# Graph network kernel: block sums fetched in loops of four, gate products beside them, tables by tile inside the passes, early weights, block numbers a step ahead

**Profiler page.** The page is one execution under the profiler, slowest core; times in us unless marked ns, Lnnn a source line. Parts: engine busy times, 40 slices in busy tenths (PEclk is TensorE's granted clock), DMA queues, the critical chain, the costliest instruction groups (busy, mean ns, idle before and its releaser), DMA issues. The chain is left out here.

```text
span 20020.7 us, 252360 instructions
## 1 busy us (share of the span) xinstructions
PE 11112.2 (56%) x70286; PEld 9134.4 (46%) x70286; DVE 11894.4 (59%) x34275; ACT 4013.6 (20%) x6961; POOL 13576.9 (68%) x13658
## 2 busy tenths in 40 slices
PE   2222054799955555555537745555233348888464
PEld 2111044444435555555523435555233348887464
DVE  6555676555545555555535557777444448887675
ACT  0000075455520000000017740000000000000684
POOL 4777375477757777777727757777677757777673
PEclk7565598899977777777758877777555569999776
DMA  1000243456578888888839989999111111111774
GB/s 27 3 3 3 63 148 124 169 231 232 229 199 257 258 257 258 257 258 258 258 80 285 284 245 318 318 318 306 37 28 28 28 27 33 33 33 30 192 194 96
DMA packets 2286148, 3204.98 MB, mean 160 GB/s; under 512 B 1386086, under 2 KB 1758374, under 8 KB 2260582
## 3 DMA queue, kind: packets, MB, share of 16 engines
q0 software_dynamic: 625184, 1570.57, 27.4%
q1 hardware_dynamic: 1322374, 1308.53, 20.9%
q10 hardware_dynamic: 338496, 324.83, 5.0%
HBM read 1854.66 MB, written 1348.07 MB: 160 GB/s over the span
## 5 line engine op out<-in xcount | busy, mean ns | idle before, releaser
L1092 PE MATMUL c_sums<-c_rows,c_onehot 128*128 128x128 f32 x23296 | 3523.2, 326 | 3002.5 <-DVEq L1067 3002.5
L1092 PEld LDWEIGHTS c_sums<-c_rows,c_onehot 128*128 128x128 f32 x23296 | 3463.4, 242 | 3062.9 <-DVEq L1067 2317.3
L1288 DVE TENSOR_TENSOR c_rows<-c_rows,c_weights 128x256 f32<-128x256 f32 x3328 | 1121.1, 415 | 1654.5 <-DMA c_rows<-z_even,c_recs 1654.5
L555 POOL DMA_INDIRECT rec_dst<-sbp_step_rec,sbp_row x1568 | 1501.2, 957 | 861.8 <-issue 483.2
L1036 POOL DMA_INDIRECT c_rows<-z_conv,c_recs x1664 | 1582.1, 951 | 627.5 <-issue 489.1
L1713 POOL DMA_INDIRECT mx_rows<-q_table,mx_recs x1664 | 1578.6, 949 | 621.7 <-issue 479.3
L1036 POOL DMA_INDIRECT c_rows<-z_odd,c_recs x1664 | 1573.4, 946 | 610.5 <-issue 506.6
L555 POOL DMA_INDIRECT rec_src<-sap_step_rec,sap_row x1568 | 1501.2, 957 | 715.7 <-issue 495.6
L1036 POOL DMA_INDIRECT p_rows<-h_table,p_recs x1664 | 1577.0, 948 | 563.8 <-issue 506.8
L1036 POOL DMA_INDIRECT c_rows<-z_even,c_recs x1664 | 1582.2, 951 | 506.8 <-issue 506.8
L1763 PEld LDWEIGHTS mx_s<-ident,mx_rows 128*128 128x128 f32 x13312 | 1749.9, 191 | 60.2
(11 more groups left out here) (445 smaller groups left out, 20461.1 us busy)
## 6 DMA issues: line engine op xcount, KB each, us to landing
z_conv<-mv_z SPq DMA_DIRECT2D x260, 960.0 KB
z_even<-sbp_product SPq DMA_DIRECT2D x294, 800.0 KB
z_odd<-sbp_product SPq DMA_DIRECT2D x196, 1200.0 KB
sums_pairs<-c_carried ACTq DMA_DIRECT2D x416, 512.0 KB, 4.7
sums_att<-at_carried SPq DMA_DIRECT2D x208, 528.0 KB, 2.9
sums_knots<-kn_carried SPq DMA_DIRECT2D x208, 504.0 KB, 2.8
mv_turn<-turns SPq DMA_DIRECT2D x208, 448.0 KB
at_lo_all<-lo_rows SPq DMA_DIRECT2D x208, 256.0 KB, 3.8
```

The source lines that it names most:

```text
L555: pool.indirect_dma_start(out=rec, out_offset=bass.IndirectOffsetOnAxis(ap=row[:, q, j:j + 1], axis=0), in_=step_rec[:, q, j, :], in_offse ...
L1092: ins = pe.matmul(sums[out](q % 2, j), onehot[:, q % 2, j, :], rhs, start=a == 0, stop=a == len(operands) - 1)
L1288: dve.tensor_tensor(v, v, w[:, j, g].unsqueeze(3).to_broadcast([P, 2, 2, 64]), ALU.mult)
```

**Starting point.**

| what | value |
| --- | --- |
| median of three runs | 20037.24 us |
| profiled execution, its time and span | 20022.44 us, span 20020.7 us |
| busy PE / DVE / ACT / POOL | 56% / 59% / 20% / 68% of the span |
| scatters of the first sort, first to last start | 223.6 to 2219.4 us |
| scatters of the second sort, first to last start | 3662.9 to 5765.8 us |
| the same stretch of the second sort (3662 to 5767) | PE 1916.08, DVE 1117.38, ACT 1143.37, POOL 1501.17 us busy, granted clock 0.97 |
| 28 issues of one queue, first sums | 3352.0 to 3392.1 us |
| 28 pairs of issues of one queue, second sums | 10076.7 to 10131.5 us |
| move pass's table by tile: first gather, next stage's first work | 10391.97 and 10426.55 us |
| weight loads ahead of the last stage: first issue, first use | 19737.28 and 19754.27 us |
| memory traffic | 3204.98 MB, mean 160 GB/s |

**Computes.**

```python
edge_index = jnp.stack([src, dst])
h = relu(layernorm(x)); x = x + segment_sum(h[dst], src)
h = relu(layernorm(x)); x = x + spline_layers(h, edge_index, edge_attr_3, ...)   # three spline convolutions
h = relu(layernorm(x)); x = x + segment_sum(h[src] * edge_weight[:, None], dst)
h = relu(layernorm(x)); x = x + gat_gru(h, W_gat, attn_l, attn_r, W_ih, W_hh, b_ih, b_hh, src, dst)

# spline convolution: eight weighted corners of z per edge, mean over the edges of a node
z = jnp.einsum('ni,kio->nko', x, W).reshape(N * K, Fout)        # K = 125
msg = jnp.einsum('es,eso->eo', basis, z[col[:, None] * K + idx])
out = segment_sum(msg, row, N) / jnp.maximum(deg, 1.0)[:, None] + b
# before the last convolution: t = h @ stn4_w + stn4_b, new_pseudo = clip(pseudo + t[col] - t[row], 0, 1)

# attention and gates
e = leaky_relu(el[src] + er[dst], 0.2); alpha = softmax of e over the edges of a dst
gi = (segment_sum(feat[src] * alpha) as rows) @ W_ih.T + b_ih
gh = h @ W_hh.T + b_hh
r, z = sigmoid(i_r + h_r), sigmoid(i_z + h_z); n = tanh(i_n + r * h_n)
h_new = elu((1 - z) * n + z * h)
```

**Patch.**

`block_sums` gives 32 blocks to each queue (36 where two results are fetched) in loops of four issues, and 34 (26) to GpSimd's gathers. The product `gh` is computed by TensorE and VectorE beside the last `block_sums`, four blocks a round, in place of a stage `th`. `by_tile` becomes `ByTile`: 13 gathers at the head of the pass through a ring of four buffers, each stored by itself, two ahead of each of the first seven chunks' loads. All small weights are loaded by the SyncE queue during the first sort's placing. In the placing, ScalarE copies the block numbers of step s + 1 when step s - 1 is placed, ahead of filling the records of step s.

```diff
@@ place_edges, ScalarE
-                def body(i):
-                    done, gone = snap(act, i + 1), snap(act, i * (16 * SC))
+                def take_blk(i, q):
+                    act.activation(step_blk[:, q], part(blk, i * 2 + q, SC), ACT.Copy).then_inc(step_taken[q], 1)
+
+                def body(i, last=False):
+                    gone = snap(act, i * (16 * SC))
                     for q in range(2):
-                        wait(act, step_placed[q], i)
-                        act.activation(step_blk[:, q], part(blk, i * 2 + q, SC), ACT.Copy).then_inc(step_taken[q], 1)
+                        if isinstance(i, int) and i == 0 and q == 0:
+                            take_blk(0, 0)
+                            take_blk(0, 1)
+                        elif not (last and q == 1):
+                            wait(act, step_placed[1 - q], snap(act, i + q))
+                            act.nop(nofuse=True)
+                            take_blk(i + q, 1 - q)
                         wait(act, scattered[q], gone)
@@ place_edges, SyncE
+            @block.sync
+            def _(sp):
+                with nc.allow_non_contiguous_dma(reason="small transposed weights"):
+                    for dst, src in small_weights:
+                        sp.dma_start(dst, src).then_inc(weights_in, 16)
+                wait(sp, weights_in, 16 * len(small_weights))
+                if beside:
                     beside.store(sp)
@@ block_sums
-    READ = 28
+    AT_ONCE = 4
+    READ = 32 if len(results) == 1 else 36
...
-            with eng.Fori(n * READ, (n + 1) * READ) as b:
-                row = eng.value_load(k["last"][0:1, bass.ds(b, 1)], min_val=0, max_val=LAST_ROW)
-                for rows, (_, _, tile) in zip(by_row, results):
-                    eng.dma_start(tile[:, bass.ds(b, 1), :].rearrange("p b w -> p (b w)"), at(rows, row)).then_inc(got[n], 16)
+            with eng.Fori(n * READ // AT_ONCE, (n + 1) * READ // AT_ONCE) as i:
+                for j in range(AT_ONCE):
+                    row = eng.value_load(k["last"][0:1, bass.ds(i * AT_ONCE + j, 1)], min_val=0, max_val=LAST_ROW)
+                    for rows, (_, _, tile) in zip(by_row, results):
+                        eng.dma_start(tile[:, bass.ds(i * AT_ONCE + j, 1), :].rearrange("p b w -> p (b w)"), at(rows, row)).then_inc(got[n], 16)
...
+            if beside:
+                beside(block, ph)
@@ by_tile, called between stages, becomes ByTile inside move_pass and attention_pass
+class ByTile:
+    PIECES, DEEP = T // P, 4
...
+    def gather(self, pool):
+        for n in range(self.PIECES):
+            r = n % self.DEEP
+            wait(pool, self.stored[r], 16 * (n // self.DEEP))
+            pool.indirect_dma_start(out=self.rows[:, r, :], out_offset=None, in_=self.blocks,
+                                    in_offset=bass.IndirectOffsetOnAxis(ap=self.k["tile_block"][:, n:n + 1], axis=0)
+                                    ).then_inc(self.got[r], 16)
+
+    def store(self, sp, pieces):
+        for n in pieces:
+            r = n % self.DEEP
+            sp.wait_ge(self.got[r], 16 * (n // self.DEEP + 1))
+            sp.dma_start(self.spread[n], self.rows[:, r, :]).then_inc(self.stored[r], 16)
+
+    def before_load(self, sp, c, q):
+        if isinstance(c.i, int) and c.i == 0:
+            self.store(sp, range(2 * q, min(2 * q + 2, self.PIECES)))
+            sp.wait_ge(self.stored[0], 16)
+        elif q == 0:
+            for r in range(self.DEEP):
+                sp.wait_ge(self.stored[r], 16 * len(range(r, self.PIECES, self.DEEP)))
@@ move_pass and attention_pass
+        tabs_by_tile = ByTile(ph, k, parts, 3 * W, spread)
...
+                    tabs_by_tile.before_load(sp, c, q)
...
+                tabs_by_tile.gather(pool)
@@ the last stage
-                block_sums(nc, "bs6", by_dst, [(132, sums_att, sums)])
+                block_sums(nc, "bs6", by_dst, [(132, sums_att, sums)], gates_beside(k, hs_padded, early["hh_t"], gh))
...
-            transform(nc, "th", k, hs, D, hh_t[:, :], 3 * D, gh)
+def gates_beside(k, padded, hh_t, gh):
...
+            def multiply(g):
+                pe.wait_ge(moved, g + 1)
+                wait(pe, taken, g)
+                for b in range(4):
+                    ins = pe.matmul(o_ps[:, b, 0:3 * D], turned[b * D:(b + 1) * D, g % 2, :], hh_t[b * D:(b + 1) * D, :],
+                                    start=True, stop=True)
+                ins.then_inc(multiplied, 1)
...
+            def take(g):
+                n = min(4, NB - 4 * g)
+                dve.wait_ge(multiplied, g + 1)
+                dve.tensor_copy(gh[:, 4 * g:4 * g + n, :], o_ps[:, 0:n, 0:3 * D]).then_inc(taken, 1)
```

More of the change, by code:

```diff
@@ L205, in _, with sort_edges @@
                     sp.wait_ge(stored, 16)
-def sort_edges(nc, name, k, key, fields, rec, W, beside=None):
+def sort_edges(nc, name, k, key, fields, rec, W, beside=None, small_weights=()):
     with Phase(nc, name) as ph:
@@ L222, in sort_edges @@
         count_edges(nc, name + "c", k, key, fields, rec, W, recs, blk, base, hist, rank, total)
-        place_edges(nc, name + "p", k, rec, W, recs, blk, base, hist, ranks, rank, total, beside)
+        place_edges(nc, name + "p", k, rec, W, recs, blk, base, hist, ranks, rank, total, beside, small_weights)
 def count_edges(nc, name, k, key, fields, rec, W, recs, blk, base, hist, rank, total):
@@ L426, in _, with place_edges @@
                 ins.then_inc(ended_found, 1)
-def place_edges(nc, name, k, rec, W, recs, blk, base, hist, ranks, rank, spare, beside):
+def place_edges(nc, name, k, rec, W, recs, blk, base, hist, ranks, rank, spare, beside, small_weights):
     with Phase(nc, name) as ph:
@@ L451, in place_edges @@
             [ph.sem(f"{n}{q}") for q in range(2)] for n in ("st", "sf", "sh", "sr", "sp", "sc"))
+        weights_in = ph.sem("weights_in")
         with nc.Block() as block:
@@ L463, in body @@
                             beside.scalar(act, i, q)
-                looped(act, SN // 2, body)
+                body(0)
+                with act.Fori(1, SN // 2 - 1) as i:
+                    body(i)
+                body(SN // 2 - 1, last=True)
                 if beside:
@@ L540, in _ @@
                 looped(pe, SN // 2, body)
-            if beside:
-                @block.sync
-                def _(sp):
+            @block.sync
[5 more added lines that the diff above has]
+                if beside:
                     beside.store(sp)
@@ L1227, in chunk, with block_sums @@
     return (c.i + (m - 1)) * ring + q
-def block_sums(nc, name, k, results):
-    READ = 28
+def block_sums(nc, name, k, results, beside=None):
+    AT_ONCE = 4
+    READ = 32 if len(results) == 1 else 36
     LAST_ROW = (NC - 1) * CH * P + CH - 1
@@ L1478, in split_parts @@
             dve.drain()
[L1481 to L1499, removed]
@@ L1502, in move_pass, with __init__ @@
-def move_pass(nc, k, rec, r1, turns, table, look, spread, moved, turned_src, weights, z_table):
+class ByTile:
+    PIECES, DEEP = T // P, 4
+    def __init__(self, ph, k, table, w, spread):
+        self.k, self.blocks = k, table.rearrange("(b p) w -> b (p w)", p=P)
+        self.rows = ph.sb("by_tile", [P, self.DEEP, P * w], BF16)
+        self.spread = spread.rearrange("(n p) w -> n p w", p=P)
+        self.got, self.stored = ph.ring("bt_got", self.DEEP), ph.ring("bt_stored", self.DEEP)
+    def gather(self, pool):
[17 more added lines that the diff above has]
+                sp.wait_ge(self.stored[r], 16 * len(range(r, self.PIECES, self.DEEP)))
@@ L1505, in move_pass @@
+def move_pass(nc, k, rec, r1, turns, table, look, parts, spread, moved, turned_src, weights, z_table):
     W, DEEP, PARTS = 4, 8, 10
@@ L1776, in _, with attention_pass @@
                     act.wait_ge(stored[q], 16 * NI)
-def attention_pass(nc, k, r4, lo_rows, kept_rows, spread, result):
+def attention_pass(nc, k, r4, lo_rows, kept_rows, parts, spread, result):
     W, OUT = 8, 4 * D + 4
@@ L1975, in spline_gnn, with clear @@
         by_dst = dict(k, last=sb("last_dst", [P, NB], I32), tile_block=sb("tile_block_dst", [P, T // P], I32))
-        constants(nc, k)
-        on_vector(nc, "hs0", lambda dve: dve.memset(hs_padded[:, NB:, :], 0.0))
+        early = {n: sb(f"early_{n}", shape) for n, shape in (
+            ("w1", [125, 64]), ("b1", [P, 64]), ("b2", [P, 64]), ("b3", [P, 64]), ("b4", [P, 3]), ("w3", [64, 64]), ("w4", [64, 4]),
+            ("b5", [P, D]), ("gat", [D, 4 * D]), ("attn", [D, 2, 4 * D]), ("gat_t", [P, P]), ("ih_t", [P, 3 * D]),
+            ("hh_t", [4 * D, 3 * D]), ("bi", [P, 3 * D]), ("bh", [P, 3 * D]))}
+        small_weights = [
+            (early["w1"][:, :], stn1_w), (early["b1"][:, :], stn1_b.partition_broadcast(P)),
+            (early["b2"][:, :], stn2_b.partition_broadcast(P)), (early["b3"][:, :], stn3_b.partition_broadcast(P)),
+            (early["b4"][:, :], stn4_b.partition_broadcast(P)), (early["w3"][:, :], stn3_w), (early["w4"][:, 0:3], stn4_w),
```

(72 more changed lines are left out.)

**Effect.** New time over old: 0.9849, so faster.

The changed kernel took 19738.8 us (median of four runs, 19713.07 to 19752.94) against 20038.7 us before: 299.9 us less, a ratio of 0.9849 with a 95% interval of 0.9835 to 0.9863. The profiled execution took 19746.21 us.

What follows compares the result with a forecast made beforehand. Stages stand in series, so each stage's loss comes off the end; GpSimd paces the sorts and block sums. Terms 90 + 80 + 70 + 30 + 37 = 307 us gave 19730 us, range 19670 to 19810.

Steps and rivals of the forecast that it cites:

- The second sort: Second sort's placing: block numbers copied a step ahead end VectorE's 399 us wait, saving 90 of the 107 us.
- The strongest way to a slower kernel: Second sort: ScalarE's new wait alternates it with TensorE, losing 340 us; with stalling tables about 20150 us; slower overall 0.01.
- The block sums: Six fetch calls: fewer GpSimd gathers, 10 us off each of five calls and 40 off the second; counted 80 us.
- the allowance of 10 us: Block sums: 80 us counted since queues must keep up with 32 blocks and gate rounds may end after the gathers.
- The gates: Last stage: the stage th, from its first copy to the bias sum, goes, saving 70 us.
- The weights: Weight loads: 17 us saved before the last stage and 4 to 7 us at four others, 37 us.
- The tables by tile: Attention and move passes: stages of 56 and 35 us go, GpSimd delays of 43 and 19 us come; net 30 us.

**Why the prediction was right, and where its steps missed.**

The main cause of the 299.9 us is three serial stretches made shorter: the fetches of block sums (94.9 us in the trace), the second sort (83.5) and the product of the gates (70.1). With the old fetch put back alone the kernel took 119.5 us more, with the old order of the block numbers 108.6 more, and with the product of the gates in a stage of its own 79.0 more. The edited stages account for 95, 83.4 and 67.7 us of these. The rest of the spans' growth lies in stages that the edits leave alone. The forecast was 307 us less, 19730 us, and 19738.8 was measured. That the total came out this close is in part luck: read from the stages, the sum of the terms is 294 us, with 15 us too little counted for the fetches, and 21 too much for the tables by tile and 6.5 for the sort.

- **The second sort, forecast 90 us, measured 83.5: right.** GpSimd waited for rows, VectorE behind it for block numbers that ScalarE copied late (399 us within 1500). With the numbers a step ahead that wait is gone and the placing takes 2019.4 us, where the first sort, which GpSimd paces, takes 1996.0. With ScalarE copying the numbers at the head of their own step again the scatters took 2102.8 us and the wait was back at 400 us. GpSimd's waits for rows fell from 119.4 to 11.7 us (not counting the one before its first scatter). Of the 23.4 us over the first sort these 11.7 are one half. The other is idle time of GpSimd for which the profile names no engine (507.3 us in place of 495.7 in the first sort). VectorE now waits for TensorE's ranks (622.6 us within 1500), and TensorE is 1934.62 us busy of 2020, so it is the likely limit of what is left; no run tested that:

```profile
3650.00:5670.00 2020.00, 1934.62 (x6519) 885.61 (x6519) 1115.87 (x1746) 1142.72 (x2533) 1501.02 (x1568) 0.96 0.61 240
```

  The strongest way to a slower kernel, that ScalarE's new wait for placed rows would put it and TensorE in turns, did not come about: none of ScalarE's waits in this stretch is for rows. Its price of 20150 us was also added up wrongly: a loss of 340 us with the fetches, gates and weights gained (187 us) gives about 20190, with nothing gained or lost on the tables by tile.

- **The block sums, forecast 80 us, measured 94.9: mechanism right, the term too small.** GpSimd's gathers, 1.25 us apart, set the end of a call, and with 28 blocks a queue and 42 gathers again the calls took their old 58.2 and 117.5 us. The mis-sized term is the allowance of 10 us taken off the 90 for queues that would have to keep up; it was needless. The time behind the last gather fell as well, from 6.9 to 6.3 us in the first call and from 10.2 to 8.1 in the second, which is the other 5 us. With the new shares but one block in each round of the queues' loops, the six calls were only 0.8 to 3.3 us longer (the first 48.7 against 47.6 us), because the next stage starts 2.4 to 2.9 us after a queue's last issue where the queue ends last, and about 6 us (5.9 to 6.4) after the start of the last gather where GpSimd does. The split of the blocks gives about 85 us, the loops of four 9.5.

- **The gates, forecast 70 us, measured 70.1: right.** Their rounds come every 1.52 us and end at 19598.9, inside the fetch, which runs to 19608.7. With nothing beside the fetch it takes the same 47.6 us.

- **The weights, forecast 37 us, measured 36: right.** The gap between the last vector work of the attention pass and the last fetch fell from 24.8 to 7.0 us. The four smaller ones give 4.0, 6.7, 3.6 and 3.7. These come from comparing the two traces; no run put the loads back alone. The scattered little loads cost the first sort nothing (1996.0 us of scatters, before 1995.8).

- **The tables by tile, forecast 30 us, measured about 9: this step failed.** I took away the stages that gathered and stored the two tables, 56 us before the attention pass and 35 before the move pass, and charged the passes with 43 and 19 us of delay on GpSimd. The delay was 52.0 and 42.2 us. In the traces the attention pass with what leads up to it is 11 us shorter (1191.3 in place of 1220.2, of which 17.8 are the weights), and the move pass 2 longer (1417.5 in place of 1415.6). The move pass was missed most: besides the bytes of the table, SyncE must load the first chunks and store their z in the same order of issue, and every gather past the fourth waits for one of its stores. SyncE's first two issues of z stores in the trace took 3.98 and 3.62 us. Here are GpSimd's first gather of the table and its first work of the pass, and then its waits there (10300 to 10400 us):

```profile
10318.55 0.94 POOL L1516 DMA_INDIRECT mv_by_tile<-t_parts,tile_block  x1 [285.82 <-POOLq L80]
...
10360.73 0.94 POOL L1608 DMA_INDIRECT mv_rows<-t_table,mv_cols  x1 [0.30 <-issue]
```

```profile
POOL mv_by_tile L1516 <- DMA t_spread<-mv_by_tile: 27.8, 6, 11.0
POOL mv_rows L1608 <- issue: 9.4, 31, 0.3
```

  With both tables back in stages of their own the kernel took 19745.1 us, only 6.3 more. With thirteen buffers instead of four it took 19724.9 us: the move pass gains 14.6 us, the attention pass only 4.9, although GpSimd's own work there starts 16 us sooner. There the bytes bind. In the kernel before, the stage moved them at this rate (us, engines' busy time, clock, DMA share, GB/s):

```profile
18585.00:18600.00 15.00, 0.00 (x0) 0.00 (x0) 0.00 (x0) 0.00 (x0) 0.96 (x2) 0.50 0.89 369
18600.00:18627.00 27.00, 0.00 (x0) 0.00 (x0) 0.00 (x0) 0.00 (x0) 0.00 (x0) 0.50 0.92 379
```

  and in the changed kernel, in the head of the pass, at this one:

```profile
18417.00:18455.00 38.00, 1.34 (x16) 1.15 (x16) 2.23 (x10) 5.92 (x6) 8.51 (x10) 0.50 1.01 366
```

  The transfer was already near the rate of the DMA engines, so moving it only made the chunks' loads share it. The Trainium skill, "DMA: Bandwidth & Descriptors", section "Issuing engines are not separate DMA queues", says that transfers started by any engine run on the same 16 DMA engines and interleave; the trace agrees, with a DMA share of 1.01 and 366 GB/s while SyncE and GpSimd both issued.

- **What no term held: TensorE's clock in one transform.** In the profiled run the first dense transform had a granted clock of 0.50, which is the 1.2 GHz level, and took 29.4 us longer than before. The change edits nothing in this stage, and the level does not follow the edits. Among the profiles of the eight kernels it ran at the lower level in five and at the upper in three: the kernel before, the one with the tables by tile in stages of their own, and the one with the gates in a stage of their own. In the second of these it was the transform of the first layer that ran at 0.50 instead. What sets the level stays open, and so does whether the change makes the lower one more frequent. The terms above add up to about 294 us. Less 29 they are 264 of the 276.2 us between the two spans, and 12 us lie elsewhere, about 5 of them in the pass behind the second sort and 3 in the transform of the attention scores; the change edits neither.

**What to carry to other kernels.**

Where stages stand in series, give each the sum of what its pacing engine does, and shorten that engine's list: moving eight gathers a call to queues that ended 11 us before the gathers was worth more than making the queues' loops leaner. Small compute put beside a fetch that it does not need is free as long as its rounds end first. A transfer that already fills the DMA engines gains little by moving into the next stage, and a short ring there makes the engine that gathers wait for the engine that stores; read the DMA share of the old stage before counting on overlap.

**What the runs showed of the hardware.**

A short transform after more than 100 us in which TensorE did nothing ran at 0.50 from end to end in five profiles; in three the granted clock was about 0.6 in its first 6 us and 0.95 to 1.00 behind them. The idle time before it does not tell them apart: 112 us in the changed kernel, which ran it at 0.50, and 112, 113 and 155 us in the three others. With the same code and matmuls, its 14 copies out spanned 32.5 us in three profiles and 60.5 or 60.6 in five. Here is one of the five at the lower level and one of the three that rose:

```profile
10088.00:10149.00 61.00, 60.90 (x268) 52.32 (x267) 13.78 (x24) 13.47 (x25) 0.00 (x0) 0.50 0.00 0
```

```profile
10099.00:10132.00 33.00, 32.77 (x268) 29.47 (x267) 13.77 (x24) 13.61 (x25) 0.00 (x0) 1.00 0.00 0
```

The first is the kernel with thirteen buffers, the second the one with the gates in a stage of their own. The clock did not rise although TensorE was busy 60.90 of 61 us. What decides the level is not shown here. The Trainium skill, "TensorE: Matmul & The Clock Gate", section "What's actually happening", names the same two states, half rate and full; the granted clock of 0.50 and 1.00 agrees. It also has the engine leave the half rate once it is active. In the first of the two rows it did not, and there the measurement decides.

This also bears on timing. Timed in turn with four of the experiments, seven runs of the kernel before fell in two groups, 20015.28 to 20024.15 us (three) and 20041.76 to 20053.25 (four), their medians about 31 us apart, which is near the size of one such transform. That the transform makes the groups is an inference: only one run of that kernel was profiled, at 20022.44 us with the transform at the upper level. Nor can it be the whole spread: beside the other two experiments the same kernel took 20017.43, 20023.98, 20046.6, 20048.62, 20048.83, 20072.58 and 20109.14 us. It does mean that a difference of 6 to 20 us between these kernels has to be read from the stages and not from the medians.
